# Two fused graph layers on one core: row broadcasts moved from TensorE to DMA through a DRAM scratch, and the batch loop recut

## The edit

Every `row_of` goes. SyncE's DMA queue now writes the k values and the per-partition maximum of q of a batch into a small DRAM scratch and reads them back broadcast to all partitions; two more transfers do the same for the norms. GpSimd shifts q and clamps the k row, and ScalarE takes the exponential of the whole row. In the turn, `adj_h` of a = b + 2 runs late, between the Gram matrix and `values(b, 0)`, where the turn began with `adj_h(c)` before. `values` stands at the end, `transpose_k` and `mix` of e lie within and behind `weighted`, h2t has two buffers, and the orders of VectorE and ScalarE follow. Prologue and last turn are changed in the same way (left out here).

```diff
 
         bank = [ctx.enter_context(nc.psum_tensor(f"bank{i}", [P, 512], f32)) for i in range(8)]
-        GT_BANK = [4, 0, 1, 7]
+        GT_BANK = [0, 1, 4, 7]
         U_BANK = [2, 3, 5, 6]
         M_BANK = [0, 1, 5, 6]
         YT_BANK = [2, 3, 4, 7]
         Y_BANK = H2T_BANK = TL_BANK = [2, 3]
         V_BANK = TG_BANK = [0, 1]
-        S_BANK = [5, 6]
-        ROW_BANK, KT_BANK = 7, 4
-        OUT_BANK, LAST_OUT_BANK = S_BANK, [2, 3]
+        S_BANK = [6, 5]
+        KT_BANK = 5
+        OUT_BANK = [4, 7]
+
+        k_scratch = nc.dram_tensor("k_scratch", [FT + 1, P], f32)
+        norm_scratch = nc.dram_tensor("norm_scratch", [2 * RT, P], f32)
 
...
+            def write_k(c):
+                sp.wait_ge(s.q_top_done, c.n + 1)
+                sp.dma_start(k_scratch.rearrange("s p -> p s"), qk[:, FT:2 * FT + 1],
+                             allow_slow_non_contiguous=True).then_inc(s.k_out, 16)
+
+            def read_k(c):
+                sp.wait_ge(s.k_out, 16 * (c.n + 1))
+                sp.dma_start(k_rows[:, :], k_scratch.rearrange("s p -> (s p)").partition_broadcast(P)).then_inc(s.k_in, 16)
+
+            def write_norms(e):
+                sp.wait_ge(s.norms_done, (RT + 1) * (e.n + 1))
+                sp.dma_start(norm_scratch.rearrange("s p -> p s"), norms[:, :, :].rearrange("p s r -> p (s r)"),
+                             allow_slow_non_contiguous=True).then_inc(s.norm_out, 16)
+
+            def read_norms(e):
+                sp.wait_ge(s.norm_out, 16 * (e.n + 1))
+                sp.dma_start(norm_row[:, :, :].rearrange("p s c -> p (s c)"),
+                             norm_scratch.rearrange("s p -> (s p)").partition_broadcast(P)).then_inc(s.norm_in, 16)
...
-                load_next_x(batch(n))
+            def turn(b, load, finish):
+                c, e = after(b, 1), after(b, -1)
+                write_k(c)
+                if finish:
+                    write_norms(e)
+                read_k(c)
+                if finish:
+                    read_norms(e)
+                    store(e)
+                if load:
+                    load_next_x(c)
+
+            write_k(FIRST)
+            read_k(FIRST)
...
-            def row_of(dst, col):
-
-                return nc.tensor.matmul(dst, col.broadcast_to((P, P)), ident[:, :], is_transpose=True,
-                                        start=True, stop=True)
-
-            def adj_h(c, values_before):
+            def adj_h(c, tiles):
 
                 pe.wait_ge(s.h_hi_done, c.n + 1)
                 pe.wait_ge(s.h_lo_done, RT * (c.n + 1))
-                for j in range(FT):
-                    if values_before and j == 2:
-                        pe.wait_ge(s.v_lo_done, RT * (c.n - 1))
-                    if values_before and j == FT - 1:
-                        pe.wait_ge(s.norm_copied, c.n - 1)
+                for j in tiles:
                     js = slice(j * P, (j + 1) * P)
...
                              for r in range(RT)]).then_inc(s.gt_done, 1)
-
-            def max_q(c):
-                pe.wait_ge(s.q_top_done, c.n + 1)
-                pe.wait_ge(s.gt_lo_done, FT * (c.n + 1))
-                row_of(bank[ROW_BANK][:, 0:P], q_top[:, 0:1]).then_inc(s.q_row_done, 1)
-
-            def rows_r(c):
-                pe.wait_ge(s.exps_done, 3 * (c.n + 1))
-                for j in range(FT):
-                    last = row_of(bank[ROW_BANK][:, j * P:(j + 1) * P], r_col[:, j:j + 1])
-                last.then_inc(s.r_row_done, 1)
 
...
             transpose_h2(FIRST)
 
-            def turn(b, _, finish):
-                c, e = after(b, 1), after(b, -1)
-                if not finish:
-                    pe.wait_ge(s.m_lo_done, 2)
-                adj_h(c, finish)
+            def turn(b, norm0, finish):
+                a, c, e = after(b, 2), after(b, 1), after(b, -1)
                 pe.wait_ge(s.h2t_hi_done, 2 * (b.n + 1))
                 pe.wait_ge(s.h2t_lo_done, 2 * (b.n + 1))
-                if not finish:
-                    pe.wait_ge(s.m_lo_done, FT)
-                pe.wait_ge(s.gt_lo_done, FT * c.n + 2)
-                values(b, 0)
-                max_q(c)
-                project(ul_hi, ul_lo, s.tl_done, TL_BANK, (0, 1))
-                project(ul_hi, ul_lo, s.tl_done, TL_BANK, (2, 3))
-                rows_r(c)
-
-                pe.wait_ge(s.v_lo_done, RT * b.n + 1)
-                project(ug_hi, ug_lo, s.tg_done, TG_BANK, (0, 1))
-                if finish:
-                    transpose_k(e)
-                project(ug_hi, ug_lo, s.tg_done, TG_BANK, (2, 3))
-                if finish:
-                    pe.wait_ge(s.kt_lo_done, b.n)
+                project(b, ul_hi, ul_lo, s.tl_done, TL_BANK, (0, 1))
+                project(b, ul_hi, ul_lo, s.tl_done, TL_BANK, (2, 3))
+                pe.wait_ge(s.gt_lo_done, FT * (c.n + 1))
+                if finish:
                     pe.wait_ge(s.v_lo_done, RT * b.n)
-
-                    mix(e, 0, OUT_BANK)
-                    mix(e, 1, OUT_BANK)
+                project(b, ug_hi, ug_lo, s.tg_done, TG_BANK, (0, 1))
+                project(b, ug_hi, ug_lo, s.tg_done, TG_BANK, (2, 3))
                 pe.wait_ge(s.tl_lo_done, 2 * (b.n + 1))
                 weighted(c, (0, 1))
                 weighted(c, (2,))
+                if finish:
+                    transpose_k(e)
                 weighted(c, (3,))
-                if finish:
-                    pe.wait_ge(s.added, RT * b.n)
                 pe.wait_ge(s.tg_lo_done, 2 * (b.n + 1))
-                half_gram(0, 0, FT // 2)
+                if not finish:
+                    pe.wait_ge(s.m_lo_done, FT)
+                half_gram(b, 0, 0, FT // 2)
+                if finish:
+                    pe.wait_ge(s.kt_lo_done, b.n)
+                    pe.wait_ge(s.yt_scaled, FT * (c.n + 1))
+                    mix(e, 0)
+                    mix(e, 1)
                 transpose_y(c)
-                half_gram(0, FT // 2, FT)
-                half_gram(1)
-                values(b, 1, 0, 1)
+                half_gram(b, 0, FT // 2, FT)
+                half_gram(b, 1)
+                if norm0:
+                    if finish:
+                        pe.wait_ge(s.added, RT * b.n)
+                    adj_h(a, (0,))
                 turn_over(b)
-                values(b, 1, 1, FT)
+                if norm0:
+                    adj_h(a, range(1, FT))
+                    pe.wait_ge(s.gt_lo_done, FT * a.n + 2)
+                values(b, 0)
                 transpose_h2(c)
-                rows_norms(b)
+                values(b, 1)
 
...
                     nc.scalar.copy(gt_hi[:, j, 0:C], bank[GT_BANK[j]][:, 0:C]).then_inc(s.gt_hi_done, 1)
 
             def exps(c):
-                act.wait_ge(s.cols_done, 2 * (c.n + 1))
-                nc.scalar.activation(r_col[:, :], cols[:, 1, :], ACT.Exp, bias=neg_shift[:, 0:1],
-                                     scale=1 - SLOPE).then_inc(s.exps_done, 1)
-                nc.scalar.activation(a_col[:, :], cols[:, 0, :], ACT.Exp).then_inc(s.exps_done, 1)
-                nc.scalar.activation(b_col[:, :], cols[:, 0, :], ACT.Exp, bias=neg_shift[:, 0:1],
+                act.wait_ge(s.q_col_done, c.n + 1)
+                nc.scalar.activation(a_col[:, :], q_col[:, :], ACT.Exp).then_inc(s.exps_done, 1)
+                nc.scalar.activation(b_col[:, :], q_col[:, :], ACT.Exp, bias=neg_shift[:, 0:1],
                                      scale=SLOPE).then_inc(s.exps_done, 1)
 
-            def copy_r(c):
-                act.wait_ge(s.r_row_done, c.n + 1)
-                nc.scalar.copy(r_row[:, :], bank[ROW_BANK][:, :]).then_inc(s.r_copied, 1)
+            def exp_row(c):
+                act.wait_ge(s.t_row_done, c.n + 1)
+                nc.scalar.activation(r_row[:, :], r_row[:, :], ACT.Exp, bias=neg_shift[:, 0:1],
+                                     scale=1 - SLOPE).then_inc(s.r_row_done, 1)
...
 
             def turn(b, norm0, finish):
                 c, a, e = after(b, 1), after(b, 2), after(b, -1)
-                high_gt(c, 0, FT)
-                if finish:
+                exps(c)
+                exp_row(c)
+                if finish:
+                    high_v(e, 1)
                     distance_kernel(e)
-                high_v(b, 0)
-                exps(c)
+                high_pw(c)
                 high_tl(b)
-                copy_r(c)
+                high_tg(b)
+                scale_y(c, 0)
+                scale_y(c, 1)
+                scale_y(c, 2)
                 if finish:
                     high_kt(e)
-                high_pw(c)
-                high_tg(b)
-                for m in range(FT):
-                    scale_y(c, m)
-                if norm0:
-
+                scale_y(c, 3)
+                if norm0:
                     normalised(a, xt[a.p], (h, s.h_done), 0, s.shift1)
+                    high_h(a)
                 relu_y(c)
                 copy_s(b, 0)
-                if norm0:
-                    high_h(a)
```

(191 more changed lines are left out.)

180 lines of the change are left out of this document (83 added, 97 removed).

## The computation

```python
# layer 0 (adj is its 256x256 weight matrix; wq, wk have 256 entries)
h = relu(layernorm(x, axis=-1))                      # (32, 256, 512)
q = einsum('c,bcn->bn', wq, h); k = einsum('c,bcn->bn', wk, h)
scores = q[:, None, :] + k[:, :, None]
scores = where(scores > 0, scores, 0.01 * scores)
att = softmax(scores, axis=-1)
agg = einsum('bcn,bmn->bcm', h, att)
x = x + relu(einsum('oc,bcm->bom', adj, agg) + bm[None, :, None])
# layer 1 (adj is now the mask of a 256x256 kernel matrix)
h = relu(layernorm(x, axis=-1))
z_l, z_g, v = h @ W_lang.T, h @ W_grav.T, h @ W_V.T
zn = z_l / norm(z_l)
A_l = relu(zn @ zn.T) * not_eye
d2 = max(sq + sq.T - 2 * z_g @ z_g.T, 0)             # sq: squared row norms of z_g
A_g = exp(-d2 / (2 * sigma**2)) * not_eye
K = w_l * rownorm(A_l * adj) + (1 - w_l) * rownorm(A_g * adj)
x = x + (K @ v) @ W_O.T
```

## The kernel as it stood

| what | value |
|---|---|
| median of three runs (range) | 1126.58 us (1126.42 to 1127.08) |
| span of the profiled execution | 1126.0 us |
| TensorE matmuls busy | 1113.2 us, 99% |
| VectorE busy | 897.1 us, 80% |
| ScalarE busy | 610.3 us, 54% |
| GpSimd busy | 79.5 us, 7% |
| granted TensorE clock in all 40 slices | 9 (90% or more of full speed) |
| ScalarE copy of 128x512 (typical single copy) | 0.59 us |
| 256 KB store, issue to landing (median of 2) | 2.0 us |
| 512 KB load of x, issue to landing (median of 32) | 3.4 us |

### Its profile

The page is one execution under the profiler, slowest core; times in us unless marked ns, Lnnn a source line. Parts: engine busy times, 40 slices in busy tenths (PEclk is TensorE's granted clock), DMA queues, the critical chain, the costliest instruction groups (busy, mean ns, idle before and its releaser), DMA issues.

```text
span 1126.0 us, 21132 instructions
## 1 busy us (share of the span) xinstructions
PE 1113.2 (99%) x7440; PEld 1009.8 (90%) x7440; DVE 897.1 (80%) x2732; ACT 610.3 (54%) x1182; POOL 79.5 (7%) x107
## 2 busy tenths in 40 slices
PE   8999999999999999999999999999999999999997
PEld 5899999989999989999989999989999989999986
DVE  4777888777888777888777888777888777889765
ACT  4655556555555555555555555555555555555641
POOL 0000000000000000000000000000000000000000
PEclk9999999999999999999999999999999999999999
DMA  5001000111000110000110100111100111100001
GB/s 205 20 20 38 24 25 28 37 37 37 28 24 23 37 37 37 33 23 19 37 37 37 37 19 19 37 37 37 37 19 19 37 37 37 37 19 20 20 20 38
DMA packets 20771, 38.54 MB, mean 34 GB/s; under 512 B 1808, under 2 KB 2320, under 8 KB 20752
## 3 DMA queue, kind: packets, MB, share of 16 engines
q1 hardware_dynamic: 20752, 38.28, 9.7%
HBM read 21.50 MB, written 16.78 MB: 34 GB/s over the span
## 4 chain that ended last, share of the span: by engine, by line
PE 97%; DVE 1%; ACT 1%; DMA 1%; issue 0%; SPq 0%; POOL 0%; DVEq 0%; POOLq 0%
PE bank L290 23%; PE bank L288 23%; PE bank L289 23%; PE bank L331 5%; PE bank L333 5%; PE bank L332 5%; PE bank L295 3%; PE bank L380 2%; PE bank L341 2%; PE bank L351 2%; PE bank L407 1%; DMA xt<-in_x 1%; PE bank L425 0%; SPq L240 0%; DVE pw L824 0%
## 5 line engine op out<-in xcount | busy, mean ns | idle before, releaser
L577 ACT ACTIVATE yt<-bank,rinv_col 128x256 f32<-128x256 f32 x128 | 56.9, 473 | 186.0 <-DVE rinv_col L833 186.0
L331 PE MATMUL bank<-gt_hi,pw_hi 128*128 128x258 f32 x512 | 145.3, 284 | 0.7 <-DVE pw_lo L762 0.5
L333 PE MATMUL bank<-gt_hi,pw_lo 128*128 128x258 f32 x512 | 144.8, 283 | 0.0
L332 PE MATMUL bank<-gt_lo,pw_hi 128*128 128x258 f32 x512 | 144.5, 282 | 0.0
L721 POOL TENSOR_TENSOR rstd<-var_eps,minus_half 128x2 f32<-128x2 f32 x64 | 55.3, 865 | 939.0 <-DVE var_eps L775 939.0
L288 PE MATMUL bank<-m_hi,h2t_hi 128*128 128x512 f32 x256 | 103.9, 406 | 0.0
L839 DVE TENSOR_TENSOR x<-xt,yn 128x512 f32<-128x512 f32 x64 | 41.4, 688 | 78.1 <-ACT yn L583 78.1
L288 PE MATMUL bank<-t_hi,h2t_hi 128*128 128x512 f32 x256 | 102.6, 401 | 0.0
L290 PE MATMUL bank<-m_hi,h2t_lo 128*128 128x512 f32 x256 | 101.6, 397 | 0.0
L289 PE MATMUL bank<-m_lo,h2t_hi 128*128 128x512 f32 x256 | 101.2, 395 | 0.0
L290 PE MATMUL bank<-t_hi,h2t_lo 128*128 128x512 f32 x256 | 100.8, 394 | 0.0
(11 more groups left out here) (158 smaller groups left out, 3130.3 us busy)
## 6 DMA issues: line engine op xcount, KB each, us to landing
xt<-in_x SPq DMA_DIRECT2D x32, 512.0 KB, 3.4
out_x<-result SPq DMA_DIRECT2D x31, 512.0 KB, 2.8
stage_a<-in_wl SPq DMA_DIRECT2D x4, 256.0 KB, 3.5
stage_b<-in_wg SPq DMA_DIRECT2D x1, 1024.0 KB, 8.2
x<-in_wv SPq DMA_DIRECT2D x1, 512.0 KB, 7.7
result<-in_wv SPq DMA_DIRECT2D x1, 512.0 KB, 8.4
out_x<-result SPq DMA_DIRECT2D x2, 256.0 KB, 2.0
wcat<-in_adj_wq_wk SPq DMA_DIRECT2D x1, 258.0 KB, 6.3
```

The lines of the kernel that those rows point to most:

```text
L331: nc.tensor.matmul(dst, pw_hi[:, j, ms], gt_hi[:, j, :], start=(j == 0), stop=False)
L332: nc.tensor.matmul(dst, pw_hi[:, j, ms], gt_lo[:, j, :], start=False, stop=False)
L333: last = nc.tensor.matmul(dst, pw_lo[:, j, ms], gt_hi[:, j, :], start=False, stop=(j == FT - 1))
L577: nc.scalar.activation(yt[:, m, :], bank[YT_BANK[m]][:, 0:C], ACT.Copy, scale=rinv_col[:, m:m + 1]).then_inc(s.yt_scaled, 1)
```

## Measured

New time over old: 1.4756, so slower.

The changed kernel took 1662.9 us (median of 4 runs, 1660.0 to 1663.84) against 1126.5 us before (4 runs); the ratio is 1.4756, with a 95% interval of 1.4735 to 1.4777. It is slower by 536 us.

What follows compares the result with a forecast made beforehand. TensorE was taken to bound the kernel. Removed transposes alone would give about 1093 us; TensorE waits of 5.5 + 0.5 us less 1.0 us saved, 5 us over some 31 turns (155 us), gave 1280 us, range 1215 to 1345.

Steps and rivals of the forecast that it cites:

- the broadcast's two transfers: DRAM write and read of the k row: some 2 us each, so its exponential ends about 2.5 us into the turn.
- The nine row transposes: Row transposes removed from TensorE's chain: about 1.0 us per batch, about 33 us over 32 batches.
- The lost cover: Ahead of `weighted`, only projections (7.2 us) cover VectorE's 9.6 us or more, which starts late; TensorE idles 5.5 us.
- free broadcasts: Case of broadcasts without cost: about 3 us of TensorE's idle time would still be left, near 1220 us.
- slower writes of four bytes an element: Case of slower scattered writes to DRAM: the time would be up to 1340 us.
- The wait ahead of `values(b, 0)`: TensorE waits there for a low part that VectorE makes after the norms: about 0.5 us more lost.
- 5 us on each of 31 turns: Net loss per turn, 5.5 + 0.5 - 1.0 us, over some 31 turns: 155 us.

## Looking back

### Why the prediction was wrong

The forecast was 1280 us (1215 to 1345), and 1662.9 us was measured. The direction and the kind of loss, TensorE waiting ahead of the attention product, were right. The step that failed is the price of the broadcast's two transfers, put at 2 us each: write and read together took 14.2 us in the turn read.

**The main cause.** TensorE stands idle in each turn until VectorE has finished a chain of work that starts only when the k row has come back from DRAM, and the small scattered write is the largest single part of that. The runs take the loss of 536 us apart, one step after another. With no DMA round trip left in the loop the kernel took 1384.06 us, so 279 us hang on the round trips. With the GpSimd clamp and the ScalarE exponential of the row done only once as well it took 1327.29 us, so 57 us hang on these. The other 201 us are left for the recut order; no run has that order with the row transposes still in place, so this share is a remainder. Of the round trips the write is the worse half: with each partition's values written in one piece of 20 bytes, and not in five scattered pieces of 4 bytes, and all round trips kept, the kernel took 1470.52 us, 192 us less than the changed kernel; with the pieces of 4 bytes put back, to the same addresses, 1762.28 us.

**The nine row transposes: right.** They were to give back about 1.0 us per turn. They are gone (222 matmul records a turn for 231), and when the 2.8 us of the lower clock and the 0.7 us around the stops are taken off TensorE's active 36.18 us, 32.7 us are left, 1.0 us less than the 33.71 us before.

**The lost cover: right in kind, and too small.** The step said that the attention product would wait for VectorE, since only 7.2 us of projections now stand ahead of it, and that VectorE and v's high part need 10.2 us behind the exponential of the row. That sum holds: in the turn read the exponential ended at 869.82 and the product started at 880.02. Not foreseen was that half of the projections, those with `ug`, wait for v's low part themselves, so that TensorE stopped for 9.40 us ahead of them and for 3.79 us ahead of the product. With both rows broadcast only once, so that broadcasts cost nothing in the loop, TensorE still waited 5.05 us in the turn read. The prediction gave 3 us, and 1220 us, for free broadcasts, 164 us less than that kernel took. Two things were mis-sized:

- The chain ahead of VectorE's work stays when the transfers are free: the maximum, two GpSimd operations and the exponential, and behind them v's high part. GpSimd's clamp of 128x512 took 2.0 us. With the clamp and the exponential done once too, the wait fell to 3.1 us, about the figure forecast, and the kernel to 1327.29 us; but that kernel leaves out work that the forecast's case keeps.
- The clock was left out of the sum. TensorE's granted clock is at its upper level (1.00, which is 2.4 GHz) in all of a turn before. In the changed kernel it falls to 0.50 (1.2 GHz) during the 9.4 us stop, the `ug` projections start at that level, and it falls again behind the second stop:

```profile
861.60:871.10 9.50, 0.17 (x2) 0.00 (x0) 1.05 (x3) 1.59 (x4) 2.17 (x2) 0.61 0.17 62
871.10:874.00 2.90, 2.83 (x13) 2.86 (x14) 2.90 (x7) 1.22 (x3) 0.00 (x0) 0.50 0.00 0
874.00:876.10 2.10, 2.10 (x19) 2.02 (x17) 2.10 (x8) 2.10 (x6) 0.00 (x0) 1.00 0.00 0
876.10:880.00 3.90, 0.12 (x2) 0.01 (x1) 3.87 (x13) 1.42 (x3) 0.00 (x0) 1.00 0.00 0
880.90:884.10 3.20, 3.20 (x17) 3.20 (x17) 3.20 (x7) 0.00 (x0) 0.00 (x0) 0.50 0.00 0
884.10:887.70 3.60, 3.60 (x32) 3.60 (x32) 1.41 (x8) 1.79 (x4) 0.71 (x1) 0.98 0.00 0
```

  These are stretches of one turn of the changed kernel, with the busy time of TensorE, weight loads, VectorE, ScalarE and GpSimd, and then the granted clock. 17 matmuls run in 3.20 us at 0.50, and 32 in 3.60 us at the upper level. By their starts, 13 `ug` matmuls took 2.87 us where 1.55 us is their time at the upper level, and 16 of the attention product took 3.42 us and not 1.90 us. The 1.3 us on `ug` cost nothing, since TensorE waited 3.79 us behind them anyway; the 1.5 us in the product lengthened the turn. In the turn with both rows broadcast once, 1.9 us were lost in the product. The Trainium skill, page "TensorE: Matmul & The Clock Gate", section "HAM oscillation — how this bites in real kernels", tells of a kernel in which a wait in each pass makes each next pass start at the low clock; the trace agrees for the stop of 9.40 us, behind which the `ug` projections start at 0.50.

**The broadcast's latency: the step that failed.** The prediction took "some 2 us for each transfer" from the smallest store of the kernel before, a store of 256 KB in long rows, and let the exponential end 2.5 us into the turn. It named slower writes of four bytes an element, but gave them only 60 us in all (1340 and not 1280 us), about 2 us per turn. The write of 2.5 KB in 640 pieces of 4 bytes took 9.67 us in the turn read until the read could be issued, and the read (320 KB into 128 partitions) landed another 4.5 us later. Together that is 14.2 us and not 4 us, and these 10.2 us are all of the delay in this turn: the exponential ended 12.7 us into the turn and not 2.5, and the product started at 22.9 us and not 12.7. TensorE's idle time was 14.0 us and not 6. The byte count was the wrong thing to go by: 1.0 KB of bm, loaded in the prologue of the kernel before, had taken 6.0 us (beside larger loads) in the trace that the prediction was made from. The Trainium skill, page "DMA: Bandwidth & Descriptors", section "Rules for kernel authors", says that a strided last dimension comes down to one descriptor per element and is to be made contiguous; the runs agree, with 1.4 us to landing for the k write in pieces of 20 bytes and 9.4 us in pieces of 4 bytes to the same addresses.

**The norms behind the k write** were not in the forecast. They don't make the k write slow: with the norms broadcast only once it took 9.6 us (median) and the kernel 1700.14 us. Why that kernel is 37 us slower is open.

**The wait ahead of `values(b, 0)`** was to be 0.5 us and was 0.8 us.

**The turns and the ends.** The forecast put 5 us on each of 31 turns, 155 us. From the first to the last maximum of q, 31 turns apart, the changed kernel takes 1524.6 us and the one before 1040.1 us, so a turn grew by 15.6 us on average, to 49.2 us, and all turns by 484 us. Another 38 us lie behind the last maximum (101.1 us to the end, and 63.5 us before the change), where TensorE waits once for 14.7 us for the last kernel matrix, and 13 us ahead of the first maximum; the forecast had nothing for either.

### What to carry to other kernels

When work is taken off the bounding engine, list what stood between each result and its consumer on that engine before and after; here the 15 us from the last low part of h2t to the product became 7 us of TensorE work, with over 9 us of another engine's work to do in them, and no saving of 1 us can pay for that. A small column should be priced by how its transfer is cut into pieces and not by its bytes (2.5 KB took 1.4 us to land in 128 pieces and 9.4 us in 640), and a round trip through DRAM needs cover for write, read and all that hangs on them. Where TensorE begins to stop in each turn, look for a stretch at the lower clock behind each stop and count it where nothing else hides it, and expect that a shorter wait in one place comes back in another until the cover is restored.

### What the hardware showed that was not expected

The DMA engines' own records of the two small writes are over long before the writes count as landed. In the turn read, the DMA share (the last but one number) is above zero only from 853 to 855, and the read was issued at 862.01:

```profile
853.00:854.00 1.00, 1.00 (x6) 0.81 (x5) 0.00 (x0) 0.00 (x0) 0.00 (x0) 1.00 0.46 4
854.00:855.00 1.00, 1.00 (x9) 0.87 (x8) 0.00 (x0) 0.41 (x1) 0.00 (x0) 1.00 0.10 1
855.00:856.00 1.00, 1.00 (x8) 0.87 (x7) 0.79 (x2) 1.00 (x3) 0.00 (x0) 1.00 0.00 0
...
860.00:861.00 1.00, 1.00 (x10) 1.00 (x10) 0.00 (x0) 0.00 (x0) 0.00 (x0) 1.00 0.00 0
```

So a low DMA share says nothing about how long a transfer of many small pieces is outstanding. The Trainium skill, page "DMA: Bandwidth & Descriptors", section "Anatomy of one DMA — SWDGE (gpsimd) path", puts most of a transfer's fixed cost of about 2.0 us, for transfers issued by GpSimd, on the confirmation that the data has landed; these were issued by SyncE. The wait behind the last record depends on the pieces: it is some 7 us here, and 1.4 us with pieces of 20 bytes, where the writes were issued at 707.45 and 707.92, the records end by 709 and the read is issued at 710.43:

```profile
708.50:709.00 0.50, 0.50 (x4) 0.41 (x3) 0.00 (x0) 0.00 (x0) 0.00 (x0) 1.00 0.15 4
709.00:709.50 0.50, 0.50 (x3) 0.33 (x3) 0.00 (x0) 0.00 (x0) 0.00 (x0) 1.00 0.00 0
```

What fills the wait, no run here shows.

GpSimd's clamp of 128x512 values took 2.0 us (2.5 us with the input 20 bytes apart), four times the 0.5 us that VectorE takes for one weights instruction of the same size and kind. The granted clock fell to 0.50 only about 0.8 us after TensorE had started again behind its second stop, so the price of a stop can show in the matmuls that follow and not in the wait itself.
